# First mixture of experts of a decoder in 19 blocks: shared expert, tokens sorted by routed expert, shared expert

## What was changed

`mixture` takes the place of `experts`. It runs 19 blocks, fixed in number: 4 blocks of shared expert 0 on the four groups, 11 blocks of rows sorted by routed expert (NR = (2*2048 + 4*511) // 512), 4 blocks of shared expert 1. Router, ranks and row numbers are computed between the steps of the first shared blocks; the rows are scattered by GpSimd, and after the last routed block gathered and added with their gates between the steps of the last shared blocks. ScalarE and VectorE split the weights in quarters. A write of zeros to sorted_in is put into the state-space stage, beside the one that the self-attention stage already has.

```diff
+    NR = (TOP * TILES * SEQ + E * (BT - 1)) // BT
+    NB = GROUPS + NR + GROUPS
+    STEPS = NB * FT
+    UP, HID, RING, XR = 3, 3, 4, 4
+    LAG = 3
+    FIRST_OUT = FT - 1 + LAG + 1
+    STORE_OUT = FIRST_OUT + 2
+    SCORES, COUNTS, PLACES = 11, 18, 19
+    MIX = FT * (GROUPS + NR) + FIRST_OUT + 2
...
# state_space, SyncE
                 load_b(1)
+                sp.wait_ge(s["zeros_set"], 1)
+                clear_blocks(core, sp, core.rows_cleared)
...
# SyncE
+                load_half(0, slice(0, 1), 0)
+                sp.dma_start(w_r[:, :, 0:E], w[f"{name}_Wr"]).then_inc(s["small_loaded"], 16)
+                load_half(0, slice(0, 1), 1)
...
+                sp.wait_ge(s["table_ready"], 1)
+                for i in range(NR):
+                    e = sp.value_load(owner[0:1, i:i + 1], min_val=0, max_val=E - 1)
+                    load_set(i + 1, bass.ds(e + shared, 1))
+                    if i == 0:
+                        sp.wait_ge(s["sorted_ready"], 16 * TOP * TILES)
+                        load_rows(0)
+                    if i + 1 < NR:
+                        load_rows(i + 1)
+                load_set(SETS - 1, slice(1, 2))
...
# GpSimd
-                with pool.Fori(0, PAIRS) as e2:
-                    for j in range(2):
-                        ...
-                        for i, (t, (hi, lo)) in enumerate(zip(raw, (w_1[j], w_2[j]))):
-                            nc.gpsimd.tensor_tensor(hi[:], t[:], zero[:].to_broadcast(t.shape), ALU.add)...
-                            nc.gpsimd.tensor_tensor(lo[:], t[:], hi[:].bitcast(F32), ALU.subtract)...
+                pool.wait_ge(core.rows_cleared, 16)
+                pool.wait_ge(s["rows_ready"], 1)
+                for t in range(TILES):
+                    for c in range(TOP):
+                        nc.gpsimd.indirect_dma_start(core.sorted_in, bass.IndirectOffsetOnAxis(ap=row[:, c, t:t + 1], axis=0),
+                                                     y[:, t, :], None).then_inc(s["sorted_ready"], 16)
+                for j in range(2):
+                    pool.wait_ge(s[f"out_stored_{j}"], 16 * ((NR + 1 - j) // 2))
+                pool.wait_ge(s["w_split"], 4 * SETS)
+                for g in range(GROUPS):
+                    if g >= 2:
+                        pool.wait_ge(s["mixed"], g - 1)
+                    ... 8 indirect gathers from sorted_out into fetched[g % 2]
...
# TensorE
+                def turn(b, k):
+                    if is_routed(b):
+                        i = b - GROUPS
+                        pe.wait_ge(s[f"block_loaded_{i % 2}"], 16 * (i // 2 + 1))
+                        source = block_in[:, i % 2]
...
+                for m in range(STEPS + LAG):
+                    n, f = divmod(m, FT)
+                    ... up product of step m, down product of step m - LAG
+                    if m == 4:
+                        ... route(0), route(1), route(2)
+                    if m == 6:
+                        route(3)
+                    if m == 9:
+                        turn_logits()
+                    if m == COUNTS:
+                        pe.wait_ge(s["router_ready"], 3)
+                        count()
+                    if GROUPS <= n + 1 < NB and f in (1, 3):
+                        turn(n + 1, f // 2)
...
# VectorE, in the loop over m
+                    if m == SCORES:
+                        scores()
+                    if m == SCORES + 2:
+                        probabilities()
+                    if m == SCORES + 3:
+                        ranks()
+                    if m == SCORES + 4:
+                        choices()
+                    if m == PLACES:
+                        places()
+                    r, late = divmod(m - FIRST_OUT, FT)
+                    if late == 0 and 0 <= r < NB:
+                        take(r)
...
+                    for g in range(GROUPS):
+                        for c in range(TOP):
+                            if m == MIX + 3 * g + c:
+                                mix(g, c)
```

More of the change, by code:

```diff
@@ L1255, in experts @@
         hid_hi, hid_lo = sb("hid_hi", [P, RING, GT], F32R), sb("hid_lo", [P, RING, GT], F32R)
[L1256 to L1259, removed]
+        score, excess, rank, place = (sb(n, [P, TILES, E]) for n in ("score", "excess", "rank", "place"))
@@ new lines, in mixture @@
+        best = sb("best", [P, TILES])
+        above, equal = (sb(n, [P, TILES, E, E]) for n in ("above", "equal"))
+        upper_h, ones = sb("upper_h", [P, P], BF16), sb("ones", [P, P], BF16)
+        chosen = sb("chosen", [P, TILES + 1, E], BF16)
+        choice = sb("choice", [P, TOP, TILES, E])
+        gate = sb("gate", [P, TOP, TILES])
+        used, start, end = (sb(n, [P, E]) for n in ("used", "start", "end"))
+        full = sb("full", [P, E, LEVELS])
+        earlier = sb("earlier", [P, E, E])
@@ L1263, in experts, with rows_of, bank, changes @@
         ps_r = ps("r")
[L1264 to L1268, removed]
-        s = core.stage_sems(name + "_", names)
-        SMALL = 5
-        def group_of(step):
-            return step // (GROUPS * FT), step // FT % GROUPS, step % FT
+        early = [ps_r, ps_a[1][0], ps_a[1][1]]
+        counts = ps_r[:, TILES * E:(2 * TILES + 1) * E].rearrange("p (t e) -> p t e", e=E)
+        names = ("small_loaded w1_loaded w2_loaded w_high w_split router_ready variance_ready scale_ready xn_ready "
+                 "columns_set logits_turned logits_copied logits_ready excess_ready exp_ready "
+                 "chosen_ready counts_ready rows_ready table_ready sorted_ready block_loaded_0 block_loaded_1 "
+                 "turned x_high x_low up_ready hid_ready hid_high hid_low down_done acc_taken "
+                 "out_stored_0 out_stored_1 fetched_0 fetched_1 mixed chain")
+        s = core.stage_sems(name + "_", names)
+        SMALL = 7
+        def rows_of(dram, i):
+            return dram.rearrange("(b p) d -> p b d", p=P)[:, i * GB:(i + 1) * GB, :]
+        def bank(b, k):
+            if b == 0:
+                return ps_u[k]
+            return early[(KT * (b - 1) + k) % 3] if b < GROUPS else ps_r
+        def changes(n):
+            return n + 1 < NB and weight_set(n + 1) != weight_set(n)
         with nc.Block() as block:
@@ L1278, in _, with load_half @@
             def _(sp):
[L1279 to L1288, removed]
+                def load_half(q, expert, half):
+                    if q:
+                        sp.wait_ge(s["w_split"], 4 * q - 2 + 2 * half)
+                    raw_b, name_w, name_b, sem = ((b_1, "W1", "b1", s["w1_loaded"]), (b_2, "W2", "b2", s["w2_loaded"]))[half]
+                    sp.dma_start(raw[half][:], w[f"{name}_{name_w}"][expert].squeeze(0)).then_inc(sem, 16)
+                    if half:
+                        sp.dma_start(raw_b[:, q % 4, :], w[f"{name}_{name_b}"][expert].squeeze(0).partition_broadcast(P)
+                                     ).then_inc(sem, 16)
+                    else:
+                        sp.dma_start(raw_b[:, q % 4, :], w[f"{name}_{name_b}"][:, expert, :].squeeze(1)).then_inc(sem, 16)
@@ new lines, in load_set, with load_rows @@
+                def load_set(q, expert):
+                    for half in range(2):
+                        load_half(q, expert, half)
+                def load_rows(i):
+                    if i >= 2:
+                        sp.wait_ge(s["turned"], KT * (GROUPS + i - 2) + KT)
+                    sp.dma_start(block_in[:, i % 2], rows_of(core.sorted_in, i)).then_inc(s[f"block_loaded_{i % 2}"], 16)
+                load_half(0, slice(0, 1), 0)
+                sp.dma_start(w_r[:, :, 0:E], w[f"{name}_Wr"]).then_inc(s["small_loaded"], 16)
@@ new lines, in _ @@
+                pool.wait_ge(s["w_split"], 4 * SETS)
+                for g in range(GROUPS):
+                    if g >= 2:
+                        pool.wait_ge(s["mixed"], g - 1)
+                    for t in range(GB):
+                        for c in range(TOP):
+                            nc.gpsimd.indirect_dma_start(
+                                fetched[g % 2][:, TOP * t + c, :], None, core.sorted_out[0:NR * BT, :],
+                                bass.IndirectOffsetOnAxis(ap=row[:, c, g * GB + t:g * GB + t + 1], axis=0)
+                            ).then_inc(s[f"fetched_{g % 2}"], 16)
@@ L1333, in route @@
[L1333 to L1376, removed]
-                            if f == 0:
-                                pe.wait_ge(s["acc_taken"], e2 * STEPS // FT + d // FT + 1)
-                            for t in range(GB):
-                                out = ps_a[d // FT % 2][t // 2][:, (t % 2) * DM:(t % 2 + 1) * DM]
-                                last = product(nc, out, [a[:, d % RING, t * P:(t + 1) * P] for a in (hid_hi, hid_lo)],
-                                               [a[:, f, :] for a in w_2[j]], f == 0 and t % 2 == 0, f == FT - 1,
-                                               skip=True)
```

(205 more changed lines are left out.)

279 lines of the change are left out of this document (121 added, 158 removed).

## The computation

```python
# B, S, D, F, O = (4, 512, 256, 1024, 256);  E, NS, K = (4, 2, 2)
gate_w (D, E), gate_b (E,)                 # the router
sw1 (NS, D, F), sb1, sw2 (NS, F, O), sb2   # shared experts
rw1 (E, D, F), rb1, rw2 (E, F, O), rb2     # routed experts
```

## Where the time went without the edit

| what | value |
|---|---|
| time, median of three runs | 2478.84 us (2478.34 to 2485.73) |
| profiled execution: its own time, its span | 2480.82 us, 2478.5 us |
| mean granted TensorE clock | 0.888 |
| TensorE busy | 1936.0 us, 78% |
| VectorE, ScalarE, GpSimd busy | 62%, 47%, 34% |
| weights, 1024 KB, 42 loads: issue to landing | 5.0 us |
| zeros to sorted_in, 7680 KB, one write | 27.6 us |
| one sorted block, 512 KB, 15 loads | 6.2 us |
| one block to sorted_out, 512 KB, 15 stores | 2.9 us |

### One profiled run, no edit

One profiled execution on the slowest core, in us unless ns is written; L12 is line 12 of the kernel. 1 busy time (PEld: TensorE's weight loads), 2 busy tenths in 40 slices (PEclk: granted clock), 3 DMA queues, 4 the chain that ended last, 5 costly groups with the idle time before them and its releaser, 6 DMA issues. The chain is left out here.

```text
span 2478.5 us, 34599 instructions
## 1 busy us (share of the span) xinstructions
PE 1936.0 (78%) x12585; PEld 1728.8 (70%) x12585; DVE 1535.8 (62%) x2153; ACT 1174.1 (47%) x2037; POOL 841.5 (34%) x387
## 2 busy tenths in 40 slices
PE   4656666556799759999999987996999619999990
PEld 2445465556799749888888976885889508888880
DVE  4989999898566663543534445665776514545445
ACT  4676768565455424434344433333444305555550
POOL 3988887975100050220211003442333260000005
PEclk8787878768899969999999998998999759999995
DMA  2100011000100020000000004001000042444413
GB/s 80 34 27 34 27 34 35 26 34 9 39 10 9 14 101 1 35 2 35 35 1 1 1 21 142 0 0 40 10 9 4 8 165 99 134 132 133 141 59 105
DMA packets 52275, 113.03 MB, mean 46 GB/s; under 512 B 9216, under 2 KB 35200, under 8 KB 46656
## 3 DMA queue, kind: packets, MB, share of 16 engines
q1 hardware_dynamic: 41024, 95.06, 11.4%
q0 software_dynamic: 3072, 8.39, 1.0%
q10 hardware_dynamic: 8064, 8.00, 0.9%
HBM read 89.28 MB, written 22.15 MB: 45 GB/s over the span
## 5 line engine op out<-in xcount | busy, mean ns | idle before, releaser
L87 PE MATMUL e_a<-e_w_lo,e_hid_hi 128*128 128x256 f32 x1248 | 352.8, 283 | 12.2 <-DVE e_hid_lo L1497 12.2
L1497 DVE TENSOR_TENSOR e_hid_lo<-e_hid,e_hid_hi 128x512 fp32r<-128x512 f32 x192 | 170.3, 892 | 309.2 <-ACT e_hid_hi L1427 308.9
L88 PE MATMUL e_a<-e_w_hi,e_hid_lo 128*128 128x256 f32 x1248 | 352.1, 282 | 0.0
L89 PE MATMUL e_a<-e_w_hi,e_hid_hi 128*128 128x256 f32 x1248 | 351.6, 282 | 0.0
L1420 ACT ACTIVATE e_hid<-e_u,e_b_now 128x512 f32<-128x512 f32 x192 | 132.6, 691 | 339.5 <-PE e_u L89 299.4
L382 PE MATMUL m_ps_t<-ident,m_h 128*128 128x128 f32 x512 | 102.3, 365 | 213.3 <-DVE m_h L684 183.2
L87 PE MATMUL e_u<-e_xnt_lo,e_w_hi 128*128 128x512 f32 x624 | 253.0, 405 | 18.0 <-ACT e_hid L1420 9.7
L87 PEld LDWEIGHTS e_a<-e_w_lo,e_hid_hi 128*128 128x128 f32 x1248 | 236.9, 190 | 29.0 <-DVE e_hid_lo L1497 14.7
L88 PE MATMUL e_u<-e_xnt_hi,e_w_lo 128*128 128x512 f32 x624 | 248.6, 398 | 0.0
L89 PE MATMUL e_u<-e_xnt_hi,e_w_hi 128*128 128x512 f32 x624 | 247.8, 397 | 0.0
L88 PEld LDWEIGHTS e_a<-e_w_hi,e_hid_lo 128*128 128x128 f32 x1248 | 236.8, 190 | 11.6
(11 more groups left out here) (344 smaller groups left out, 4927.8 us busy)
## 6 DMA issues: line engine op xcount, KB each, us to landing
e_raw<-in_e_W SPq DMA_DIRECT2D x42, 1024.0 KB, 5.0
m_b_all<-m_rows SPq DMA_DIRECT2D x32, 512.0 KB, 3.6
sorted_in<-zeros SPq DMA_DIRECT2D x1, 7680.0 KB, 27.6
e_block_in<-sorted_in SPq DMA_DIRECT2D x15, 512.0 KB, 6.2
sorted_out<-e_block_out ACTq DMA_DIRECT2D x15, 512.0 KB, 2.9
x_context<-in_context SPq DMA_DIRECT2D x16, 256.0 KB, 2.7
x_stream<-in_x SPq DMA_DIRECT2D x4, 512.0 KB, 4.8
out<-x_stream SPq DMA_DIRECT2D x4, 512.0 KB, 2.7
```

The source lines that it names most:

```text
L87: nc.tensor.matmul(out, lh, rl, start=first, stop=False, skip_group_check=skip)
L88: nc.tensor.matmul(out, ll, rh, start=False, stop=False, skip_group_check=skip)
L89: return nc.tensor.matmul(out, lh, rh, start=False, stop=last, skip_group_check=skip)
L1497: nc.vector.tensor_tensor(hid_lo[:, n % RING, :], hid[:, n % HID, :], hid_hi[:, n % RING, :].bitcast(F32), ALU.subtract).then_inc(s["hid_l ...
```

## Expected

The prediction took TensorE to bound both mixtures. The last step near 1364 us instead of 1475 gave 111 us less; with 6 us given back it forecast 2373 us, range 2340 to 2412 us.

## On the chip

New time over old: 0.9638, so faster.

The changed kernel takes 2391.57 us (median of four runs, 2390.86 to 2393.12) where the kernel before, measured beside it, takes 2481.14 us. The ratio is 0.9638, with an interval of 0.962 to 0.9656: 3.6% faster, about 90 us. The profiled execution spans 2390.9 us, 87.6 us less than before, at a granted TensorE clock of 0.883 on average.

The account below looks back on a forecast made before the run.

Parts of the forecast that it names:

- The start: Ahead of the first mixture's steps: first weights fetched first and two quarters split, so step 0 at about 874 us.
- The wait for the scatter: Behind step 25 of the first mixture: TensorE stands about 35 us, from 950 until the first sorted block lies in SBUF, about 985.
- The first mis-sized term: Row numbers in the first mixture: after step 19 plus about 5 us of VectorE operations, 63 us after step 0, at 937.
- The second mis-sized term: First mixture behind the wait: 88 routed steps at 3.05 us and 38 others at 2.91, 379 us in all.
- The 6 us given back: First mixture: 6 us of the gain lost to TensorE's slower clock after the wait and VectorE's routing work between steps.
- The gathers under the last shared blocks: End of the first mixture: the gathers should fit under the last shared blocks; no time was given for them.
- The early write of zeros: State-space stage: the write of zeros, 27.6 us, should fit under that stage.
- The rival that the weights' loads would not keep up: Routed blocks: loads and splits lag, 11 blocks take 35 us instead of 24.4, 117 us lost, about 2490 us; slower 0.03.

## Afterwards

### Why the prediction held, and where its terms were off

The measured outcome is 3.6% less time, about 90 us, and its main cause is that 40 of 192 steps of the first mixture are gone. A step that bounds TensorE takes 2.82 us undisturbed, so they are worth 112.8 us. With four sorted blocks added to the changed kernel (15 in place of 11, 184 steps) it took 2490.22 us, 98.65 us more, and was 0.27% slower than the kernel before. The other gain, a start of the steps 38.5 us earlier, is taken back inside the mixture, by one stop of TensorE for 35.8 us and by about 2.35 us in each block that has transposes between its steps.

Point by point, with what the prediction said and what came:

- It put the kernel at 2373 us, by a last step at 1364 us in place of 1475 and 6 us more given back. The time is 2391.57 us and the last low half starts at 1386.8 us. Direction and range held, and so did the mechanism in the main: an earlier start, fewer steps, and one stop for the scatter. The forecast was 18.6 us too low.
- The start: it expected the first up product near 874 us, since the first weights come first and the softmax no longer stands ahead. It came at 871.96 us. That step held.
- The wait for the scatter: it expected TensorE to stand 35 us behind step 25, from 950 to 985 us, because 32 scatters, 42 us in all, and the block's load follow the row numbers. TensorE stood 35.8 us, but from 957 to 993 us. That the length agrees so well is partly luck: both ends came 7 to 8 us late, and from the first scatter to TensorE's going on it took 45.8 us (947.2 to 993.0) where the prediction's terms make 48.2. With half of the scatters left out it stood 15.5 us and the kernel took 2372.81 us, so the scatter sets this wait.
- The first mis-sized term: the row numbers were to be ready at 937 us, and the first scatter came at 947.2. The prediction priced the first 20 steps at 2.91 us each, 58 us, and let the work between them delay the row numbers by nothing. From the first up product to the low half of step 19 it took 71 us (871.96 to 943.0). The first three blocks take 9.8 us over eight steps of 2.82 us each, and single steps there last 6.2 and 7.0 us.
- The second mis-sized term: the rest, 126 steps, was put at 379 us and took 394 (993.0 to 1386.8). The prediction took 3.05 us a step for sorted blocks, an average over the second mixture that also holds steps without transposes, and 2.91 us for the last four shared blocks. Every block behind the stop that has transposes woven into its steps takes 24.9 us, 3.11 us a step, the shared ones too. Of the excess over 2.82 us a step, the larger part was TensorE waiting for VectorE to empty the single PSUM bank: with one step more between the two halves of the transposes, a block took 23.4 us and the kernel 2371.23 us.
- The 6 us given back for TensorE's slower clock after the wait and for the router's work were too few, and the router's share was looked for at the wrong engine: the 9.8 us above come from TensorE's own products and transposes (the router's alone take 7.1 us), while VectorE's routing operations lengthened no step lastingly (the row numbers made one low half come 5.15 us after the one before it, and the next followed after 0.60). The granted clock averaged 0.56 over the stop, 957 to 993 us, with 0.50 from 965 us on, and was 0.99 over the 394 us behind it. The three steps around the stop took 49.4 us where the same three of a later block take 10.8; less the 35.8 us of the stop, about 2.8 us went into the restart at the lower clock and the refilling of the pipeline, which no run separates. The first 7 us behind the stop had a granted clock of 0.59; by my estimate this alone loses 7 x 0.41 = 2.9 us.
- The gathers under the last shared blocks did fit. The steps of the last blocks run on with single steps of 5.0 us at most and the next stage's first layer-norm operation starts 9.6 us after the last low half, much as before (9.8 us).
- The early write of zeros did fit: the state-space stage moved by 1.4 us.
- The rival that the weights' loads would not keep up, for 35 us a sorted block, did not come: a sorted block takes 24.9 us, the same to 0.1 us in all of them.

What the prediction did not see is that hiding the router in this way was no gain at all. With the whole router put back in front of the first step, together with the transposes and the weights' split that the changed kernel has between its first steps, and the blocks as changed, the steps began 27.1 us later (906.8 us), but the scatter then ran under the first shared blocks, there was no stop, the first blocks ran at 2.82 us a step, and the kernel took 2366.88 us, 24.7 us less than the changed one.

Part of why the router in front was dear before lies in GpSimd, which split weights beside it. In the kernel before, four layer-norm operations of VectorE and the GpSimd split next to them (timeline: start us, us, operation):

```profile
872.97 9.02 DVE L123 TENSOR_SCALAR e_xn<-x_stream,ln 128x256 f32<-128x256 f32 x4
...
873.66 3.60 POOL L1312 TENSOR_TENSOR e_w_hi<-e_raw,e_zero 128x2048 fp32r<-128x2048 f32 x1 [3.99 <-DMA e_raw<-in_e_W]
```

With the router in front and the splits on ScalarE and VectorE, the same four take

```profile
872.60 1.37 DVE L123 TENSOR_SCALAR e_y<-x_stream,ln 128x256 f32<-128x256 f32 x4
```

1.37 us in place of 9.02. The Trainium skill, page "SBUF — State Buffer", section "SBUF: two separate sides", says that VectorE, in an operation that uses two ports or has two inputs in SBUF, and GpSimd take a shared port pair as an exclusive lock, where the loser is blocked for the whole of the other's instruction. The trace agrees: the longest of these operations takes 4665 ns where their median is 409 ns, an addition of about one GpSimd split (3.6 to 4.6 us in that stretch). The softmax and the ranks, for which the first ReLU then waited, show the same: four of their VectorE operations between 899.2 and 914.4 us took 2.17, 3.77, 3.72 and 4.71 us beside the splits, and 0.22, 0.22, 0.42 and 0.42 us in the kernel with the router in front. No run here separates this effect from the rest of the old prelude. The 18.1 us that the old steps lost beyond 2.82 us each lie mostly where the engines' loops turn over, with single steps of 10.0 and 11.7 us; their cause was not tested.

### What to carry to other kernels

When a kernel is bound by the same engine step after step, price a restructuring by the steps that it removes at their undisturbed length, and then look for the longest serial chain that the new order needs before its next kind of block can start. Work on a chain to a later block (here scores, ranks, row numbers, 32 scatters, a block load) should be started as early as it can be, even in front of the steps, and not spread thin among them: hidden work that feeds a long wait comes back as the wait (here 24.7 us). An average step length from a neighbouring loop should be split into plain steps and steps with something woven in before it is used as a price.

### What the runs showed of the hardware

- An indirect scatter of 128 rows of 1 KB occupies GpSimd for 0.96 us, and the next follows 0.30 us later. The 31 intervals between 32 of them took 39.5 us in the changed kernel, most of them in the stop, and 43.1 us with the router in front, where the steps ran beside them. Steps beside the scatter do not by themselves slow it: the first seven intervals hardly differ in the two kernels (9.12 and 9.25 us), with steps beside them in both. With the router in front every second interval later on took about 1.55 us; the cause was not tested. Landing took 2.4 us (median), and 3.5 to 7.2 us for the first eight. The Trainium skill, page "DMA: Bandwidth & Descriptors", section "Anatomy of one DMA — SWDGE (gpsimd) path", gives a fit of 2.0 us plus the bytes over 436e3 per us; my estimate from it for 131 KB is 2.3 us, which the trace's median bears out. For the kernel the spacing of about 1.27 us counted, not the landing.
- In a stop of TensorE of 36 us the granted clock averaged 0.56, with 0.50 over its last 28 us, the lower of its two levels (1.2 of 2.4 GHz). It was 0.59 in the first 7 us of work behind the stop and 1.00 from there to the end of the mixture, and the restart, with the pipeline's refilling, cost only about 2.8 us.
